# Another table for the order of steps in a two-layer attention and feed-forward kernel

### What does this kernel compute?

```python
x = x + L0_xattn(layernorm(x), ctx, ctx)      # 16 heads of 16, relative positions clipped at +-16
x = x + L0_ffn(layernorm(x))                  # argmax router, 4 experts 256->1024, gelu, 1024->256, layernorm
x = x + L1_xattn(layernorm(x), ctx, ctx)      # 16 heads of 16, causal
x = x + L1_ffn(layernorm(x))                  # ternary weights, inputs rounded to 8 bits

# in L0_xattn
logits = einsum('bhqd,bhkd->bhqk', q, k) + einsum('bhqd,qkd->bhqk', q, rel_k)
w = softmax(logits)
x = einsum('bhqk,bhkd->bhqd', w, v) + einsum('bhqk,qkd->bhqd', w, rel_v)
```

### Which lines change?

Only the table of steps differs. Every step keeps its operations, its semaphores and its transfers.

```diff
 ORDER_TABLE = """
     scores 0
-    scores 1, values0 0
-    scores 2, probs_T 0
-    scores 3
-    scores 4, sums 0
-    scores 5
-    scores 6, probs_T 1, probs_T 2, probs_T 3
-    scores 7, inverse 0, probs_T 4, probs_T 5, weigh 0, probs_T 6, sums 1
-    scores 8
-    scores 9, inverse 1, probs_T 7
-    scores 10, unload 0
-    scores 11
-    scores 12
-    scores 13, probs_T 8, probs_T 9, weigh 1, band_T 0, probs_T 10, unload 1, probs_T 11
-    scores 14, sums 2, rel_v 0, weigh 2, inverse 2, out0 0, ffn_stats 0, probs_T 12
-    scores 15, keys1 0, ffn_in 0, probs_T 13, probs_T 14, unload 2, sums 3, router 0, probs_T 15, values1 0, experts 0, weigh 3, inverse 3
-    up 0, band_T 1, unload 3, up 1, rel_v 1, up 2, out0 1, up 3, gelu 0, ffn_stats 1
-    up 4, ffn_in 1, up 5, router 1, up 6, experts 1, ffn_out 0, up 7, down 0, l1_stats 0
-    up 8, gelu 1, down 1, up 9, up 10, up 11, l1_in 0
-    up 12, gelu 2, gelu 3, l1_q 0, up 13, up 14
-    scores 16, up 15
-    scores 17, down 2
-    scores 18, ffn_out 1, l1_stats 1, down 3, probs_T 16, probs_T 17, probs_T 18
+    scores 1
+    scores 2, values0 0
+    scores 3, probs_T 0
+    scores 4
+    scores 5, probs_T 1
+    scores 6, sums 0, probs_T 2, probs_T 3
+    scores 7
+    scores 8, inverse 0
+    scores 9, probs_T 4
+    scores 10, sums 1, probs_T 5
+    scores 11, weigh 0
+    scores 12, unload 0, probs_T 6, probs_T 7
+    scores 13
+    scores 14
+    scores 15, inverse 1, weigh 1, probs_T 8, keys1 0, unload 1, probs_T 9, probs_T 10, band_T 0
+    sums 2, values1 0, sums 3, probs_T 11, inverse 2, rel_v 0, probs_T 12, probs_T 13, out0 0
+    ffn_stats 0, probs_T 14, weigh 2, probs_T 15, ffn_in 0, band_T 1, unload 2, router 0, weigh 3
+    unload 3, inverse 3, experts 0, rel_v 1, up 0, out0 1, ffn_stats 1, up 1, up 2
+    ffn_in 1, up 3, router 1, gelu 0, up 4, up 5, up 6, experts 1, gelu 1
+    ffn_out 0, up 7, down 0, down 1, up 8, up 9, gelu 2, up 10, l1_stats 0
+    up 11, l1_in 0, up 12, gelu 3, l1_q 0, up 13
+    scores 16, down 2, up 14, up 15
+    scores 17
+    scores 18, down 3, probs_T 16, ffn_out 1, probs_T 17
     scores 19
-    scores 20, l1_in 1, sums 4
+    scores 20, probs_T 18, l1_stats 1
     scores 21, probs_T 19
-    scores 22, inverse 4, l1_q 1, probs_T 20, probs_T 21
-    scores 23
-    scores 24, unload 4, probs_T 22, weigh 4, probs_T 23, sums 5
+    scores 22, weigh 4, l1_in 1, sums 4
+    scores 23, inverse 4, probs_T 20, l1_q 1, unload 4, probs_T 21, probs_T 22
+    scores 24, sums 5, probs_T 23
     scores 25
     scores 26, inverse 5
-    scores 27, unload 5, probs_T 24, sums 6, weigh 5, probs_T 25
+    scores 27, weigh 5, probs_T 24, unload 5, probs_T 25
     scores 28
     scores 29
-    scores 30, probs_T 26, probs_T 27
-    scores 31, out1 0, inverse 6, probs_T 28, weigh 6, probs_T 29, x3_stats 0, probs_T 30, probs_T 31, sums 7, unload 6, inverse 7
-    weigh 7, unload 7, quantise 0, out1 1, x3_stats 1, bit 0, quantise 1, bit 1, finish 0, finish 1
+    scores 30, sums 6, probs_T 26, probs_T 27
+    scores 31, out1 0, inverse 6, unload 6, probs_T 28, weigh 6, sums 7, probs_T 29, probs_T 30
+    x3_stats 0, probs_T 31, inverse 7, unload 7, weigh 7, quantise 0, out1 1, x3_stats 1, bit 0
+    quantise 1, finish 0, bit 1, finish 1
 """
```

### Where does the old version spend its time?

One profiled execution on the slowest core, in us unless ns is written; L12 is line 12 of the kernel. 1 busy time (PEld: TensorE's weight loads), 2 busy tenths in 40 slices (PEclk: granted clock), 3 DMA queues, 4 the chain that ended last, 5 costly groups with the idle time before them and its releaser, 6 DMA issues.

```text
span 152.9 us, 2835 instructions; the slowest of 8 cores (145.4 to 152.9 us)
## 1 busy us (share of the span) xinstructions
PE 128.1 (84%) x994; PEld 112.2 (73%) x994; DVE 80.9 (53%) x326; ACT 61.9 (40%) x181; POOL 36.3 (24%) x49
## 2 busy tenths in 40 slices
PE   7499898929898059989999999999999959999722
PEld 7297686827786059878899998899998739896400
DVE  5512677883599225475403323071522688769783
ACT  3213139983468613353040201002008757798200
POOL 6699920005000516250000520013000120000110
PEclk9956999995999758999999999999999999999975
DMA  6699495898554299944200053000000000000001
GB/s 93 189 263 291 133 219 118 153 298 268 134 214 139 13 254 343 423 175 114 71 4 2 0 159 116 4 0 0 4 0 0 0 0 0 4 4 0 4 0 69
DMA packets 7625, 16.34 MB, mean 107 GB/s; under 512 B 1724, under 2 KB 3900, under 8 KB 7484
## 3 DMA queue, kind: packets, MB, share of 16 engines
q1 hardware_dynamic: 5964, 10.14, 25.8%
q0 software_dynamic: 1504, 5.90, 11.6%
q10 hardware_dynamic: 144, 0.13, 0.2%
HBM read 13.01 MB, written 2.87 MB: 104 GB/s over the span
## 4 chain that ended last, share of the span: by engine, by line
PE 36%; DMA 24%; DVE 14%; ACT 10%; issue 9%; SPq 5%; POOL 1%; DVEq 0%; ACTq 0%
PE PS L821 23%; DMA w_scr<-w 7%; DMA const_mem<-in_consts 6%; ACT rel L549 5%; PE PS L1007 5%; DMA wf_mem<-in_wf 4%; ACT w L549 3%; DMA rel<-e_scr 3%; SPq L407 3%; DVE sm L671 3%; PE PS L898 2%; DMA band<-w_scr 2%; DMA e_scr<-band 2%; PE PS L925 2%; PE PS L961 1%
## 5 line engine op out<-in xcount | busy, mean ns | idle before, releaser
L549 ACT ACTIVATE rel<-sm,mx 128x256 f32<-128x256 f32 (+1 forms) x48 | 24.8, 549 | 12.2 <-DVE mx L671 12.2
L431 POOL TENSOR_TENSOR rs<-rs,minus_half 128x1 f32<-128x1 f32 x10 | 5.9, 594 | 72.3 <-DVE rs L601 72.1
L671 DVE CUSTOM_DVE_ANT_0 sm<-PS,rel 128x256 f32<-128x256 f32 x32 | 18.0, 611 | 3.0 <-issue 3.0
L898 PE MATMUL PS<-k,q 128*128 128x256 f32 x64 | 16.5, 400 | 0.4 <-DVE mx L671 0.4
L821 PE MATMUL PS<-w,w_mem 128*128 128x128 f32 x128 | 15.9, 278 | 0.0
L821 PE MATMUL PS<-rel,w_mem 128*128 128x128 f32 x128 | 15.7, 278 | 0.0
L821 PEld LDWEIGHTS PS<-rel,w_mem 128*128 128x128 f32 x128 | 14.9, 192 | 0.4
L821 PEld LDWEIGHTS PS<-w,w_mem 128*128 128x128 f32 x128 | 14.9, 192 | 0.2
L898 PEld LDWEIGHTS PS<-k,q 128*128 128x128 f32 x64 | 12.3, 204 | 2.3 <-DVE mx L671 0.8
L925 PE MATMUL PS<-const_mem,rel 128*128 128x128 f32 x80 | 12.7, 292 | 1.1 <-ACT wt L509 1.0
L671 DVE CUSTOM_DVE_ANT_0 sm<-PS,mask_add 128x256 f32<-128x256 f32 (+1 forms) x32 | 9.8, 352 | 7.1 <-issue 6.2
(11 more groups left out here) (157 smaller groups left out, 216.1 us busy)
## 6 DMA issues: line engine op xcount, KB each, us to landing
w_mem<-in_w POOLq DMA_DIRECT2D x4, 1024.0 KB, 11.0
rel<-e_scr SPq DMA_DIRECT2D x8, 158.0 KB, 3.6
late_mem<-in_late SPq DMA_DIRECT2D x1, 1028.0 KB, 11.1
wf_mem<-in_wf POOLq DMA_DIRECT2D x1, 1024.0 KB, 6.2
w_mem<-in_pack_x SPq DMA_DIRECT2D x1, 768.0 KB, 10.4
e_scr<-band SPq DMA_DIRECT2D x2, 384.0 KB, 3.3
band<-w_scr SPq DMA_DIRECT2D x4, 192.0 KB, 2.9
w_mem<-in_pack_r SPq DMA_DIRECT2D x1, 640.0 KB, 8.7
```

What stands on the lines that cost most here:

```text
L431: Gp.tensor_tensor(rs[:, n:n + 1], rs[:, n:n + 1], minus_half[:, :], ALU.pow).then_inc(rs_ready, 1)
L549: ins = A.activation(dst, sm[:, n % S_RING, i, 0:nk], ACT.Exp, bias=mx[:, a, h:h + 1], scale=-1.0, accum_out=sums[:, a, h:h + 1])
L671: ins = V.tensor_tensor_reduce(out=sm[:, n % S_RING, i, 0:nk], in0=bank(n % S_RING)[:, i * S:i * S + nk], in1=added, scale=1.0, scalar=3.0 ...
L898: ins = TE.matmul(bank(n % S_RING)[:, i * S:i * S + nk], q, k, start=True, stop=True)
```

### How long did it take before?

| | us |
|---|---|
| median of 3 runs | 156.75 |
| lowest, highest | 154.59, 167.15 |
| the profiled execution | 155.17 |
| span of its slowest core | 152.9 |
| TensorE busy | 128.1 (84%) |
| VectorE busy | 80.9 (53%) |
| ScalarE busy | 61.9 (40%) |
| GpSimd busy | 36.3 (24%) |

### What happened to the run time?

Run time went up by 2.0%.

The kernel with the new table takes 157.62 us (median of 20 runs, 155.81 to 159.66). The kernel before, with more runs than were known at the prediction, takes 155.25 us (20 runs). Some executions of either kernel fall into a slower state, so the ratios in this document compare the means of the runs outside it: 157.1 against 154.1 us, 1.0199, 95% interval 1.0153 to 1.0246. By the medians of all runs the difference is 1.5%. That the new kernel is slower is clear; whether by more than 2% is not.

What follows compares the result with a forecast made beforehand. TensorE was taken to bound the kernel's middle, with one long idle stretch at the first band; 4.8 us moved into it less 1.5 us gave 3.3 us gained. From 156.75 us it predicted 153.2 us, between 149.8 and 156.8.

Steps and rivals of the forecast that it cites:

- 4.8 us of work moved into a wait: Before the first band's transposes: two score steps, second layer's keys and one transpose step (1.17 + 1.17 + 1.89 + 0.60) fill TensorE's 5.68 us wait.
- 1.5 us for what is lost again: Allowance for the second band's transposes moved ahead of the router and for the less covered chain to the first expert product.
- should arrive near 66 us, about when TensorE comes: Ahead of the router: with the last scores earlier, the second band's second-half reload can follow the first half's at once.
- a chain that is less well covered: From first output over statistics and router to first expert product: fewer other steps left to cover it; within the 1.5 us.
- main case: Middle of the kernel: the fill gains 3.3 us, which reaches the end; faster by over 2% had chance 0.56.
- sentence on the other side: Ahead of the router: second band's reload 6 us late amid expert weights, holding VectorE and TensorE; 158 us; slower by over 2%: 0.14.

### Why was the prediction wrong?

Forecast were 153.2 us. The sum behind it, 4.8 us of work moved into a wait less 1.5 us for what is lost again, gives 3.3 us off 156.75, which is 153.45; the last 0.25 us have no term. Measured is 2.0% slower by the ratio, and 157.62 against 155.25 us by the medians.

**The main cause** is the place of the second band's transposes (the second band is the second token tile's skewed band of probabilities, stored to DRAM and loaded again in two halves). The new table puts them ahead of the router, in front of the first expert product, and there TensorE and VectorE stand until the band has come back from DRAM: TensorE for 4.1 to 9.6 us on the eight cores, 6.93 us on the slowest. With these steps and those of the second tile that need them put back behind the first expert product, and all else of the new table kept, the kernel took 152.69 us, 4.9 us less than with the whole table and 1.7% less than the kernel before. Put into the old table, together with the second layer's values that had to move in front of it, the early place made it 163.12 us, 5.0% slower than before.

**The step that failed** is the sentence that the second band "should arrive near 66 us, about when TensorE comes", and with it the term of 1.5 us for this and for a chain that is less well covered. TensorE did come at 65.69 us on the slowest core; the band was masked at 72.03, and the wait alone was 7.9 us in the median of the eight cores. The reasoning was half right: with the last scores earlier, the store of the band's second half starts earlier, at 58.7 us instead of 63.7 in the medians of the eight cores. But 66 us leaves less than 5 us for the store and the reload behind 61.14 us, where the first half's reload was issued, and that fits only the length that the store has in the kernel before, where it runs after most of the expert weights' traffic (DMA engines busy 0.44 of the time from 67.6 to 70.8 us on its slowest core). From the store's first issue to the reload's it took 3.1 us there and 8.9 us in the new kernel (medians), in the middle of the weights' transfers, with the DMA engines busy for 0.99 of the time from 58 to 66 us on the slowest core. So the reload of the second half went out at 68.2 us instead of 67.5, and the five microseconds of head start were lost. With 2 MB of the weights asked for only after the store, it took 3.9 us, the reload went out at 60.9 us (medians), and the kernel took 152.81 us with the same table. The trace of the kernel before had the warning: the first half of that very band, stored amid the same weights at 51.52 us, was reloaded only at 61.14. The prediction names the second of these times and doesn't ask why it lies 9.6 us behind the first.

The Trainium skill, DMA: Bandwidth & Descriptors, section on queues, rings and completion order, says that each DMA engine takes turns between the queues it has work for, packet by packet. The traces fit this, though no run shows the turns themselves: the last piece of the store on one queue took 9.21 us to land while up to 3 MB of weights moved on another, and 1.82 us with 2 MB of them held back.

**What the wait cost beside its length.** After the idle stretch the granted clock was 0.50 for 5.6 us, the 1.2 GHz level, where 2.4 is the other. The second band's transposes took 1.51 us instead of 0.82 at full clock, and a weighing of values 1.94 instead of 1.08. With TensorE kept busy in the wait by 28 products that nothing uses, the stretch from those transposes to the first expert product fell from between 6.8 and 8.7 us to between 5.1 and 6.7 on the eight cores, and the kernel took 156.36 us. The prediction left this out, in its main case and in its sentence on the other side.

The Trainium skill, TensorE: Matmul & The Clock Gate, section on HAM oscillation, describes the same: a wait for a DMA lets the clock fall, and the group of products behind it starts slow. The trace agrees, with 0.66 from 66 to 72.5 us and 0.50 after.

**The gain that was forecast is there, but it came from another place.** The prediction meant 4.8 us of moved work to fill a wait of 5.68 us for the first token tile's band. That wait is of the slowest core; on the eight cores it is 1.6, 1.6, 1.6, 1.7, 3.0, 3.6, 5.1 and 5.7 us, so on the median core a filler for it was worth about half of the 4.8 us. It did not shrink either: the new kernel waits 2.6 to 5.2 us for the first band, 3.8 us in the median against 2.3 before. On the slowest cores TensorE came there at 48.0 us instead of 49.4 in spite of the added work; its waits for ScalarE's exponentials, 3.5 us before and 0.8 after, are enough to account for that, and it was busy for 26.67 us of the stretch from 20 to 50 us, against 24.97 before. With the second band's steps put back, the first expert product started at 66.9 us in the median, against 69.4 in the kernel before. That is about as much as the rest of the table gained (1.7%, 2.6 us); which of its moves brought it was not taken apart. Near the forecast of 3.3 us it is by luck: the fill that it rested on did not happen.

**The rival was named.** The sentence on the other side (the second band's reload comes late amid the expert weights and holds both queues, 158 us) is what happened, mechanism and time; it left out only the clock. It had too small a chance, as the 66 us stood without a working and not as an estimate that depends on what else moves.

**Why 7 us of wait cost only 2 to 3.** A rough account from the rows of the two slowest cores: the first expert product started at 80.36 us against 73.35 on the slowest cores, 7.0 us later. In front of it now stand the second band's transposes and its relative-value products, some 3.1 us at full clock (0.82 and 2.2 us), which the kernel before does later. A later wait of 1.9 us for the second layer's normalised input, on every core before, is gone after. 7.0 - 3.1 - 1.9 = 2.0 us, and the spans differ by 2.3. No run tested this account.

### What carries over to other kernels?

When a table lets a transfer start earlier, take its length from the traffic of its new moment and not from its old row: look at another transfer of the same size that ran in that traffic. Steps that wait for a round trip through DRAM belong behind work that is ready, in every in-order queue that they stand in; here a few microseconds too early cost the wait and then the clock. And read a wait on all cores before spending it: in the kernel before, the eight spans (145.4 to 152.9 us) rise with the wait for the first band (1.6 to 5.7 us), and the slowest core is the one that waited longest.

### What did the runs show of the hardware that was not expected?

The same store of four pieces of 79 KB took 3.1 us from first issue to the reload's issue in one place of the program and 8.9 us in another, 5 us earlier, in the medians of eight cores.

The expert weights' own arrival was not the limit in the new kernel, but it came close: with the second band's steps put back, the first expert product waited 1.7 to 3.3 us for them on three of the eight cores, the slowest among them.
